# The last stage reordered: expert rows summed while the shared experts are computed

### What does this kernel compute?

```python
shared_out = silu(x @ shared_gate_w.T) * (x @ shared_up_w.T) @ shared_down_w.T
...
y = einsum('tei,ehi->teh', hmid, down_proj)
out = einsum('teh,te->th', y, combine) + shared_out
...
x = layernorm(x + out)
```

### Which lines change?

TensorE: `shared` is split into `gate_up` and `down`. The down products of a chunk run by halves of the contraction, first half 0 of all four tiles, then half 1 of two tiles, then half 1 of the other two; the two transposing steps of the next chunk stand between these three groups. VectorE: for each chunk it now does `add_shared(c - 1)`, `product(c)`, the statistics of chunk c - 1 (four `bn_stats`, four `bn_aggr`, without a wait after each) and then the sums of the four tiles of chunk c, which are added to `xall` before the shared experts' result is. ScalarE normalises four chunks behind, no longer three, and GpSimd works out the reciprocal deviation three chunks behind, no longer two. Counts and shapes of the instructions on each engine stay as they were.

```diff
@@ -1307,18 +1307,16 @@
                 pe.wait_ge(after.px_free[v], last_use(("TOTAL", 1) if v else ("RK", 0)) + 1)
             pe.wait_ge(after.s_shared, 16 * 2)
 
-            def transposed(c):
-
-                pe.wait_ge(s_x[c], 16)
-
-                for k in range(KD):
-                    wait(pe, tr_done, KD * c + k)
-                    for t in range(TS):
-                        mm = pe.transpose(px[:, 0, t * P:(t + 1) * P], xall[:, c * TS + t, k * P:(k + 1) * P], ident[:])
-                    mm.then_inc(tr_full, 1)
-
-            def shared(c, another):
-
+            def transposed(c, k):
+
+                if k == 0:
+                    pe.wait_ge(s_x[c], 16)
+                wait(pe, tr_done, KD * c + k)
+                for t in range(TS):
+                    mm = pe.transpose(px[:, 0, t * P:(t + 1) * P], xall[:, c * TS + t, k * P:(k + 1) * P], ident[:])
+                mm.then_inc(tr_full, 1)
+
+            def gate_up(c):
 
                 pe.wait_ge(tr_done, KD * (c + 1))
                 for half in range(HALVES):
@@ -1329,16 +1327,16 @@
                             mm = pe.matmul(gu_ps[:, half, a, :], sgu[:, half, k, a * EI:(a + 1) * EI],
                                            x1T[:, k, :], start=(k == 0), stop=(k == KD - 1))
                         mm.then_inc(gu_full, 1)
-                if another:
-                    transposed(c + 1)
-                pe.wait_ge(hm_done, HALVES * (c + 1))
-
-                wait(pe, dn_added, c)
-                for t in range(TS):
-                    for half in range(HALVES):
-                        mm = pe.matmul(dn_ps[:, t, :], sg[:, half, t * P:(t + 1) * P], sd[:, half, :],
-                                       start=(half == 0), stop=(half == HALVES - 1))
-                mm.then_inc(dn_full, 1)
+
+            def down(c, half, tiles):
+
+                pe.wait_ge(hm_done, HALVES * c + half + 1)
+                if half == 0:
+                    wait(pe, dn_added, c)
+                for t in tiles:
+                    mm = pe.matmul(dn_ps[:, t, :], sg[:, half, t * P:(t + 1) * P], sd[:, half, :],
+                                   start=(half == 0 and t % 2 == 0), stop=(half == HALVES - 1), skip_group_check=True)
+                return mm
 
             pe.wait_ge(after.s_gu, 16 * (E // 4))
             pe.wait_ge(s_w, 16 * (E // 4))
@@ -1388,9 +1386,18 @@
             pipeline(pe, step, between=lambda: pe.wait_ge(tab_back, 2))
 
             pe.wait_ge(y_done, NTILE)
-            transposed(0)
+            for k in range(KD):
+                transposed(0, k)
             for c in range(NCH):
-                shared(c, c + 1 < NCH)
+                gate_up(c)
+                down(c, 0, range(TS))
+                if c + 1 < NCH:
+                    transposed(c + 1, 0)
+                down(c, 1, range(TS // 2))
+
+                if c + 1 < NCH:
+                    transposed(c + 1, 1)
+                down(c, 1, range(TS // 2, TS)).then_inc(dn_full, 1)
 
         @block.scalar
         def _(act):
@@ -1443,9 +1450,9 @@
             copies(0)
             for c in range(NCH):
                 shared(c, c + 1 < NCH)
-                if c - 3 >= 0:
-                    normalise(c - 3)
-            for g in range(NCH - 3, NT // GR):
+                if c - 4 >= 0:
+                    normalise(c - 4)
+            for g in range(NCH - 4, NT // GR):
                 normalise(g)
 
         @block.gpsimd
@@ -1486,9 +1493,9 @@
                 pool.tensor_tensor(gb[:, j % GB, 0:TOPK // 2], gb[:, j % GB, 0:TOPK // 2], gb[:, j % GB, TOPK // 2:],
                                    ALU.add).then_inc(thirds, 1)
 
-                if j % GR == 2 and j > 2 * GR:
-                    ln_rstd(j // GR - 2)
-            for g in range(NT // GR - 2, NT // GR):
+                if j % GR == 2 and j > 3 * GR:
+                    ln_rstd(j // GR - 3)
+            for g in range(NT // GR - 3, NT // GR):
                 ln_rstd(g)
 
         @block.vector
@@ -1645,33 +1652,41 @@
                     table_b(i - 4)
 
             pipeline(ve, step, between=lambda: ve.wait_ge(tab_back, 2))
-            product(0)
-            add_shared(0)
-
-            for j in range(NT):
-
-                if j % TS == 1 and j // TS + 1 < NCH:
-                    product(j // TS + 1)
-                if j % TS == 3 and j // TS + 1 < NCH:
-                    add_shared(j // TS + 1)
-                if j % TS == 0:
-                    ve.wait_ge(dn_added, j // TS + 1)
+
+            def sum_rows(j):
 
                 ve.wait_ge(thirds, j + 1)
                 ve.tensor_reduce(row_sum[:, j % 2, :], gb[:, j % GB, 0:TOPK // 2].rearrange("p k d -> p d k"), AX.X,
                                  ALU.add).then_inc(third_sum, 1)
                 ve.wait_ge(third_sum, j + 1)
                 ve.tensor_tensor(xall[:, j, :], row_sum[:, j % 2, :], xall[:, j, :], ALU.add).then_inc(added, 1)
-                ve.wait_ge(added, j + 1)
-                ve.bn_stats(stats[:, j, :], xall[:, j, :]).then_inc(ln_step, 1)
-                ve.wait_ge(ln_step, 2 * j + 1)
-                ve.bn_aggr(mv[:, j, :], stats[:, j, :]).then_inc(ln_step, 1)
-                if j % GR == GR - 1:
-                    g = slice(j + 1 - GR, j + 1)
-                    ve.wait_ge(ln_step, 2 * j + 2)
-                    ve.tensor_scalar(minus[:, g], mv[:, g, 0], -1.0, None, ALU.mult)
-                    ve.tensor_scalar(var[:, g], mv[:, g, 1], LN_EPS, None, ALU.add).then_inc(var_done, 1)
-
+
+            def statistics(c):
+                ve.wait_ge(dn_added, c + 1)
+                tiles = range(TS * c, TS * (c + 1))
+                for j in tiles:
+                    ve.bn_stats(stats[:, j, :], xall[:, j, :]).then_inc(ln_step, 1)
+                ve.wait_ge(ln_step, 2 * TS * c + TS)
+                for j in tiles:
+                    ve.bn_aggr(mv[:, j, :], stats[:, j, :]).then_inc(ln_step, 1)
+                g = slice(TS * c, TS * (c + 1))
+                ve.wait_ge(ln_step, 2 * TS * (c + 1))
+                ve.tensor_scalar(minus[:, g], mv[:, g, 0], -1.0, None, ALU.mult)
+                ve.tensor_scalar(var[:, g], mv[:, g, 1], LN_EPS, None, ALU.add).then_inc(var_done, 1)
+
+
+            for c in range(NCH):
+                if c > 0:
+                    ve.wait_ge(added, TS * c)
+                    add_shared(c - 1)
+                product(c)
+                if c > 0:
+                    statistics(c - 1)
+                for j in range(TS * c, TS * (c + 1)):
+                    sum_rows(j)
+            ve.wait_ge(added, NT)
+            add_shared(NCH - 1)
+            statistics(NCH - 1)
 
 
 def build(nc, A, out):
```

More of the change, by code:

```diff
@@ L1200, in experts @@
         row_ps = ps[0:1, 2 + ROW_AT % 2, P:3 * P]
-        assert NTILE % 8 == 0
+        assert NTILE % 8 == 0 and GR == TS
         last_q, last_par = NCH - 1, 1
```

### What did one profiled run look like?

The page is one execution under the profiler, slowest core; times in us unless marked ns, Lnnn a source line. Parts: engine busy times, 40 slices in busy tenths (PEclk is TensorE's granted clock), DMA queues, the critical chain, the costliest instruction groups (busy, mean ns, idle before and its releaser), DMA issues. The chain is left out here.

```text
span 1743.3 us, 26107 instructions
## 1 busy us (share of the span) xinstructions
PE 1260.3 (72%) x5848; PEld 894.2 (51%) x5911; DVE 1472.7 (84%) x2748; ACT 880.5 (51%) x1750; POOL 1164.8 (67%) x772
## 2 busy tenths in 40 slices
PE   6556666758567566765856756646699999999995
PEld 2334344435434444443543444445478888788553
DVE  3899999999999999999999999995566667666587
ACT  4756656656655655665656564431233333333233
POOL 0746746759858866975985885875477555555674
PEclk9788789679688778977968877776899999999998
DMA  8112002103202301310320230625766555555685
GB/s 275 43 36 71 16 25 67 43 28 111 87 5 95 127 2 56 121 49 28 110 87 3 84 126 1 254 69 180 238 198 207 173 170 182 170 176 171 248 285 188
DMA packets 103886, 200.60 MB, mean 115 GB/s; under 512 B 16496, under 2 KB 63728, under 8 KB 102768
## 3 DMA queue, kind: packets, MB, share of 16 engines
q1 hardware_dynamic: 78544, 129.22, 24.2%
q0 software_dynamic: 21024, 66.09, 10.1%
q10 hardware_dynamic: 4224, 4.19, 0.7%
HBM read 124.74 MB, written 74.71 MB: 114 GB/s over the span
## 5 line engine op out<-in xcount | busy, mean ns | idle before, releaser
L937 POOL TENSOR_TENSOR dbu<-dtu,bb 128x1024 f32<-128x1024 f32 x256 | 603.7, 2359 | 268.8 <-DVE hc L1033 264.4
L1024 DVE TENSOR_TENSOR_SCAN h<-da_ps,carry,dbu 128x512 f32<-128x512 f32 x512 | 627.1, 1265 | 34.6 <-ACT da_ps L861 27.2
L861 ACT ACTIVATE da_ps<-early_room,a_neg 128x512 f32<-128x512 f32 x512 | 348.5, 681 | 323.1 <-DVE h L1024 321.5
L759 PE MATMUL y_ps<-identity,hc 128*128 128x128 f32 x2048 | 342.5, 324 | 115.1 <-DVE hc L1033 114.0
L759 PEld LDWEIGHTS y_ps<-identity,hc 128*128 128x128 f32 x2048 | 307.7, 170 | 39.1 <-issue 24.1
L736 PE MATMUL px<-early_room 128*128 128x512 f32 x576 | 307.5, 665 | 13.8 <-issue 7.0
L1479 POOL DMA_INDIRECT results<-g,place x224 | 214.8, 959 | 150.4 <-issue 97.2
L1033 DVE TENSOR_TENSOR hc<-h,cb_ps 128x1024 f32<-128x1024 f32 x256 | 307.4, 1201 | 6.6 <-PE cb_ps L748 2.9
L748 PE MATMUL cb_ps<-bc,sel 128*128 128x512 bf16 x194 | 90.1, 465 | 298.3 <-DVE hc L1033 298.3
L748 PEld LDWEIGHTS cb_ps<-bc,sel 128*128 128x128 bf16 x256 | 26.3, 103 | 512.0 <-DVE hc L1033 495.8
L1366 PE MATMUL ps<-early_room,gT 128*128 x896 | 233.4, 383 | 0.4
(11 more groups left out here) (193 smaller groups left out, 1548.0 us busy)
## 6 DMA issues: line engine op xcount, KB each, us to landing
xg<-expert_rows SPq DMA_DIRECT2D x224, 160.0 KB
bb<-b_rows SPq DMA_DIRECT2D x128, 256.0 KB, 3.3
early_room<-results SPq DMA_DIRECT2D x32, 768.0 KB, 6.0
early_room<-guT_d SPq DMA_DIRECT2D x8, 1024.0 KB, 14.4
expert_rows<-pads POOLq DMA_DIRECT2D x2, 2560.0 KB, 10.5
early_room<-xT_d SPq DMA_DIRECT2D x8, 512.0 KB, 3.8
xr<-x_d SPq DMA_DIRECT2D x8, 512.0 KB, 5.2
x_rows<-x SPq DMA_DIRECT2D x8, 512.0 KB, 4.1
```

The costliest lines, as they stand in the source:

```text
L759: mm = pe.matmul(y_ps[:, t, m * P:(m + 1) * P], hc[:, s % 2, m, t * P:(t + 1) * P], ident[:], is_transpose=True, start=(s % NST == 0 and m ...
L861: act.activation(da_ps[:, m, :], dt[par][:, mt, :], ACT.Exp, scale=a_neg[:, mt, n:n + 1]).then_inc(da_full, 1)
L937: pool.tensor_tensor(dbu[:, s % 2], dtu[:, MH * half:MH * (half + 1), :], bb[:, n, :].unsqueeze(1).to_broadcast([P, MH, CH]), ALU.mult).th ...
L1024: ve.tensor_tensor_scan(h[:, s % HR, m, :], da_ps[:, m, :], dbu[:, s % 2, m, :], carry[:, n, m0 + m:m0 + m + 1], ALU.mult, ALU.add).then_i ...
```

### What were the times without the change?

| what | us |
| --- | --- |
| median of three runs | 1743.89 |
| profiled execution, its own time | 1745.56 |
| its span in the profile | 1743.3 |
| last routed product scaled (L1640 ends) | 1624.9 |
| gate and up products of chunk 0 start (L1329) | 1627.62 |
| gathers of expert rows issued from (L1288) | 1629.13 |
| GpSimd's first addition of rows (L1486) | 1633.49 |
| second `product` of chunk 0 (L1598), starts, takes | 1634.87, 0.69 |
| gate and up products of chunk 7 end (L1329) | 1719.49 |
| last layer norm statistics on VectorE end (L1673) | 1736.37 |
| DMA share of 1640 to 1660, 1680 to 1700 | 0.83, 0.88 |
| granted clock from 1640 to 1720 | 1.00 |

### What did the forecast say?

The prediction took TensorE and VectorE as almost balanced after the change, with VectorE setting the end: it would finish near 1728.3 us, 8 us before 1736.37, with the tail unchanged. It forecast 1736 us, between 1732 and 1740.

### Did it help?

Change in run time: -0.51%.

The kernel after takes 1736.46 us (median of five runs, 1734.96 to 1737.39), the kernel before 1745.63 in the same comparison: a ratio of 0.9949, 95% interval 0.9934 to 0.9963, or 9 us less. The profiled execution of after took 1734.96 us, with a span of 1732.7.

The account below looks back on a forecast made before the run.

Parts of the forecast that it names:

- A chunk costs TensorE about 11.3 us when down products stand between the transposing steps: TensorE, last stage: down products hide ScalarE's copy, a wait of 0.67 us; a chunk falls from 12.11 to about 11.3 us.
- VectorE sums the rows of chunk 0 in its former idle time: VectorE, start of the last stage: chunk 0's expert rows are summed in the 4.48 us formerly idle before its first addition.
- VectorE's work is unchanged, 11.3 to 11.4 us a chunk, so VectorE sets the end and TensorE is ahead of it: Last stage: VectorE needs 11.3 to 11.4 us a chunk against TensorE's about 11.3, almost balanced, and VectorE sets the end.
- The sum: VectorE, at work almost without a pause from the second chunk on, ends 8 us sooner: VectorE after the second chunk's products at 1646.8: remaining work plus about 1.5 us of waits ends near 1728.3, not 1736.37.
- The tail behind the last statistics is unchanged: End of the kernel, behind VectorE's last statistics: deviation, normalising and store take as long as before.
- The second product of a chunk waits for the end of its gate and up products, with VectorE's queue behind it, up to 1752 us: VectorE, strongest way to end slower: 2.8 us lost in each of six further chunks gives about 1752 us; slower given 0.03.
- DMA may give back one or two us: DMA, already busy for 0.83 to 0.88, could give back one or two us of the gain.

### Why the prediction held, and which step of it failed

The main cause of the measured gain is the new order on VectorE (with the normalising that follows it a chunk later, which wasn't tried apart). With it alone, and TensorE's old order, the kernel took 1741.09 us against 1746.35 for the kernel before; with TensorE's new order alone it took 1744.42 against the same; with both 1736.46, against 1745.63 in its own comparison. VectorE's order has two parts: it sums the expert rows while TensorE still works on the shared experts of the same chunk, and it takes the statistics of four tiles in a row. Behind the last gate and up products VectorE now needs 11.79 us instead of 16.96; with the statistics tile by tile again and a wait behind each operation it needed 13.75. So about 3.2 of these 5.2 us come from summing earlier and 2.0 from the statistics. TensorE's order is worth 4.5 us of the last stage once VectorE has its new order (114.79 to 110.28 us), and 2.8 without it.

- *A chunk costs TensorE about 11.3 us when down products stand between the transposing steps.* Right: undisturbed chunks start 11.33 us apart, and the copy's wait of 0.67 us is gone. The forecast's terms add up to 11.23 (6.87 + 3.46 + 0.9); gate and up products took 6.96. Over all seven the mean is 11.44.
- *VectorE sums the rows of chunk 0 in its former idle time.* Right: the first sum starts 12.3 us into the stage (1634.71), before at 16.4 (1641.29).
- *VectorE's work is unchanged, 11.3 to 11.4 us a chunk, so VectorE sets the end and TensorE is ahead of it.* This step failed. Its work went down to 10.2 us: from one shared addition to the next it took 11.71, of which 1.15 were a wait for TensorE and 0.38 a stretched operation. The term that was mis-sized is the statistics, 22 us for eight chunks (2.75 each); without a wait behind each operation they overlap, and a chunk's take about 2 us. Much of the rest is overlap as well: a product starts 1.14 us after the start of a shared addition of 1.22, and the forecast added durations. With the statistics tile by tile again and a wait behind each of their operations, they took 0.9 us longer a chunk, VectorE's chunk came to 11.0 us of work, and the kernel to 1740.29 us. So TensorE sets the pace in the kernel after: with two of its eight down products left out the time fell to 1730.84 us.
- *The sum: VectorE, at work almost without a pause from the second chunk on, ends 8 us sooner.* That the number came out right is in part luck. VectorE's last statistics were forecast 103.4 us into the stage and came 103.4 us into it (1725.83 less 1622.42). From its statistics of chunk 0 on (1646.04) that was 79.8 us, but only some 72 of its own work, where the forecast had 80 without waits; 3.3 us of stretched small operations and 4 to 5 us of waits for TensorE filled the rest. The slower VectorE of the forecast and the real TensorE happen to have the same rhythm, 11.3 us, and what VectorE did sooner behind the last chunk (11.79 us of rest instead of the forecast's 14.4, from 1713.9 to 1728.3) made up for 1.70 us which TensorE lost to its clock in chunk 0 and for 0.7 us of two longer chunks.
- *The tail behind the last statistics is unchanged.* Right: 6.86 and 6.87 us.
- *The second product of a chunk waits for the end of its gate and up products, with VectorE's queue behind it, up to 1752 us.* The forecast expected VectorE to be late enough to escape it behind the second chunk. It wasn't: the wait is 2.75 us in the second chunk and 0.77 to 1.15 in four of the other six. It costs nothing all the same, because TensorE sets the pace and VectorE has that time to spare.
- *DMA may give back one or two us.* It didn't: DMA was busy for 0.96 of 1640 to 1660 us, but VectorE's sums had no idle time in front of them.

How much the 1.70 us of clock count in the median isn't known: they are read from one profile of each kernel.

### What carries over to other kernels?

Where two engines feed each other chunk by chunk, work out the floor of each for a chunk; a change to one pays only down to the other's floor, so two changes that are worth 2 and 5 us alone can be worth 9 together. Put work that needs only early data ahead of the wait for the late data, and issue independent small operations in a row with one wait behind the row, rather than in pairs with a wait each (measured here for `bn_stats` and `bn_aggr`). When a sum agrees with the result, look at the chain of waits all the same: here the sum was right with the wrong engine in it.

### What did the runs show of the hardware?

**A small VectorE operation waits for GpSimd.** L1674 is `tensor_scalar` on 128x4 elements and takes 0.17 us where GpSimd has no addition under way (1725.60). Four of the eight in the kernel after are longer, and end with the addition of rows that GpSimd has under way. VectorE's and GpSimd's timelines of after:

```profile
1659.22 1.34 DVE L1674 TENSOR_SCALAR xr<-xr 128x4 f32<-128x4 f32 x1
...
1670.55 1.64 DVE L1674 TENSOR_SCALAR xr<-xr 128x4 f32<-128x4 f32 x1
```

```profile
1656.82 3.72 POOL L1493 TENSOR_TENSOR early_room<-early_room 128x768 f32<-128x768 f32 x2 [1.36 <-DMA early_room<-results]
...
1668.45 3.71 POOL L1493 TENSOR_TENSOR early_room<-early_room 128x768 f32<-128x768 f32 x2 [0.86 <-DMA early_room<-results]
```

L1674 ends at 1660.56 and 1672.19, the second of each pair of additions at 1660.54 and 1672.16; the other two, of 0.49 and 0.55 us, end within 0.04 us of an addition too. In all the four lose 3.3 us (4.7 less eight times 0.17), of which some 0.7 reached TensorE (80.05 us for seven chunks, less seven times 11.33). In the kernel before it is the same: of eight such operations (L1672) one is longer, 0.67 us, and it ends at 1668.25, beside an addition that ends at 1668.22. The sum of rows, `bn_stats` and the additions with an operand in PSUM ran beside GpSimd at their usual length. The Trainium skill, "SBUF — State Buffer", section "Who interferes with whom", says that a `tensor_scalar` in a two-port mode and a GpSimd operation exclude each other for a whole instruction, and `tensor_reduce` is free of it; the rows agree. That L1674 runs in such a mode is not shown here, and another form of the operation wasn't tried, so the cause is read from the coinciding ends and not shown by a run.

**Waits between VectorE's operations, with the order that goes with them, cost time here.** Eight statistics operations took 1.84 us as two rows of four with a wait behind each row, and 2.78 in pairs with a wait behind each operation. The Trainium skill, "VectorE: DVE Perf Modes", section "The DRAIN you can't avoid", reports eight copies for which a semaphore behind each cost nothing extra. Here every operation sets its semaphore in both kernels; what differs is VectorE's waiting on it, and the order, and that costs 0.9 us.

**The clock fell with no change in front of it.** Windows of after (stretch, its length, busy us of PE, PEld, DVE, ACT, POOL, granted clock, DMA share, GB/s):

```profile
1624.00:1627.00 3.00, 2.31 (x7) 1.05 (x7) 0.00 (x0) 0.60 (x1) 0.96 (x1) 0.72 0.25 90
1627.00:1630.00 3.00, 3.00 (x7) 1.25 (x6) 0.00 (x0) 0.60 (x1) 0.00 (x0) 0.71 0.75 246
```

The granted clock is 0.72 and 0.71 there, means of windows in part at the lower of the clock's two levels (1.2 of 2.4 GHz): four of the first weight loads of chunk 0 follow each other at 0.85 us, the later ones at 0.43. The first gate and up products took 8.83 us, the next 7.12:

```profile
1625.16 8.83 PE L1327 MATMUL ps<-x1T,sgu 128*128 128x512 f32 x16 [0.69 <-ACT x1T L1416]
...
1638.21 7.12 PE L1327 MATMUL ps<-x1T,sgu 128*128 128x512 f32 x16
```

In the kernel with VectorE's new order alone it is 0.85 and 0.58 in the same two windows, and 8.68 us. The kernel before and the other three experiments have 1.00 throughout after the same waits of TensorE (0.58, 0.69 and 0.69 us between short bursts), and 7.13 us. Why these two, isn't settled.
